# Value products ahead of both halves of the score products in an attention pipeline

**Trace summary.** How to read it: one execution, slowest core, us unless ns; L and a number is a source line. 1 busy time by engine, 2 the same in 40 slices (tenths; PEclk the granted TensorE clock), 3 DMA queues, 4 the chain that set the end, 5 groups by cost and what they waited for, 6 DMA issues and landing times. The chain is left out here.

```text
span 2301.9 us, 68105 instructions
## 1 busy us (share of the span) xinstructions
PE 2180.1 (95%) x23831; PEld 1945.6 (85%) x23831; DVE 1610.2 (70%) x3615; ACT 1346.2 (58%) x3104; POOL 927.9 (40%) x1956
## 2 busy tenths in 40 slices
PE   8699999999969999999969999999998899999998
PEld 4489999999958888888867999999997788888887
DVE  6388888888856767767765777777776565666664
ACT  1498888888853333333328878888885434333332
POOL 3267777777732333333331333333332222232221
PEclk9899999999989999999989999999998899999999
DMA  8100000000010000000120000000000101111111
GB/s 266 63 25 19 20 20 17 20 20 17 21 27 11 22 21 21 11 20 21 44 62 7 21 16 18 18 16 17 18 18 18 33 22 42 41 41 41 41 27 45
DMA packets 64135, 72.88 MB, mean 32 GB/s; under 512 B 6986, under 2 KB 62366, under 8 KB 64032
## 3 DMA queue, kind: packets, MB, share of 16 engines
q1 hardware_dynamic: 63456, 70.91, 10.9%
q10 hardware_dynamic: 576, 0.59, 0.1%
HBM read 60.56 MB, written 10.91 MB: 31 GB/s over the span
## 5 line engine op out<-in xcount | busy, mean ns | idle before, releaser
L1327 PE MATMUL mg_yp<-w_hi,mg_h_hi 128*128 128x288 f32 x1152 | 346.1, 300 | 20.4 <-DVE mg_upd L1222 18.2
L1233 DVE CAST mg_h_hi<-mg_hid 128x512 fp32r<-128x512 f32 x288 | 133.5, 464 | 315.0 <-ACT mg_hid L1296 295.8
L1281 ACT ACTIVATE mg_x_hi<-mg_xs 128x256 fp32r<-128x256 f32 x128 | 53.5, 418 | 503.8 <-DVE mg_xs L170 503.8
L1329 PE MATMUL mg_yp<-w_hi,mg_h_lo 128*128 128x288 f32 x1152 | 340.4, 296 | 0.0
L1328 PE MATMUL mg_yp<-w_lo,mg_h_hi 128*128 128x288 f32 x1152 | 339.5, 295 | 0.0
L1159 POOL TENSOR_TENSOR mg_x_lo<-mg_xs,mg_x_hi 128x256 fp32r<-128x256 f32 x128 | 94.4, 738 | 462.7 <-ACT mg_x_rest L1283 462.7
L1327 PEld LDWEIGHTS mg_yp<-w_hi,mg_h_hi 128*128 128x128 f32 x1152 | 217.1, 188 | 53.3 <-DVE mg_upd L1222 27.8
L1296 ACT ACTIVATE mg_hid<-mg_hp,b 128x512 f32<-128x512 f32 x288 | 189.2, 682 | 124.7 <-PE mg_hp L1318 123.2
L1312 PE MATMUL mg_hp<-mg_x_hi,w_hi 128*128 128x512 f32 x576 | 238.7, 414 | 4.5 <-ACT mg_x_rest L1283 4.5
L1313 PE MATMUL mg_hp<-mg_x_hi,w_lo 128*128 128x512 f32 x576 | 227.2, 394 | 0.0
L187 POOL TENSOR_TENSOR rs<-ve,mhalf 128x1 f32 (+1 forms) x192 | 140.7, 733 | 211.6 <-DVE ve L181 200.7
(11 more groups left out here) (180 smaller groups left out, 5740.4 us busy)
## 6 DMA issues: line engine op xcount, KB each, us to landing
at_gate<-gate SPq DMA_DIRECT2D x256, 72.0 KB, 2.6
mg_gate<-gate SPq DMA_DIRECT2D x64, 288.0 KB, 4.2
x<-in_x SPq DMA_DIRECT2D x8, 1152.0 KB, 13.6
out_x<-x SPq DMA_DIRECT2D x16, 576.0 KB, 5.1
mod_wm<-in_mod_w SPq DMA_DIRECT2D x4, 864.0 KB
w_lo_raw<-in_fc_w SPq DMA_DIRECT2D x6, 432.0 KB, 5.2
w_lo_raw<-in_fc_w SPq DMA_DIRECT2D x4, 576.0 KB, 4.2
wqkv_rest<-qkv_rows SPq DMA_DIRECT2D x128, 6.8 KB
```

The costliest lines, as they stand in the source:

```text
L1327: pe.matmul(dst, h_hi[:, r, cols], w2_hi[:, m, :], start=(m == 0), stop=False)
L1329: last = pe.matmul(dst, h_lo[:, r, cols], w2_hi[:, m, :], start=False, stop=(m == MT - 1))
```

**Starting point.**

| | before |
|---|---|
| median of 3 runs | 2303.6 us (2294.66 to 2306.4) |
| the profiled execution's own time | 2303.66 us |
| its span | 2301.9 us |
| TensorE matmul busy | 2180.1 us (95%) |
| VectorE busy | 1610.2 us (70%) |
| ScalarE busy | 1346.2 us (58%) |
| GpSimd busy | 927.9 us (40%) |
| mean granted TensorE clock | 0.979 of full |
| TensorE busy from 1320 to 1820 us, mostly attention of layer 1 | 481.64 us of 500 |

**Task.**

```python
qkv = (ln(x) * (1 + scale) + shift) @ w_qkv + b_qkv      # 288 -> 864
q, k, v = split_heads(qkv)                               # 16 heads of 18
q, k = ln(q, g_q), ln(k, g_k)                            # layer 0 only
attn = softmax(einsum('bhqd,bhkd->bhqk', q, k) * 18 ** -0.5)
o = einsum('bhqk,bhkd->bhqd', attn, v)
x = x + gate * (o @ w_proj + b_proj)
# then: x = x + gate2 * (gelu(modulated_ln(x) @ w1 + b1) @ w2 + b2)
```

**Modification.** The call that emits the even half of the score products is moved from in front of the value products to behind them, in the turns of both layers. The odd half follows it at once. Every wait stays with its own group of products. No product is added or left out.

```diff
@@ layer 0 @@
                         if within(i, T):
                             vacated(i, ("prT1e", 1, 5), ("kTe", 1, 3), ("xs", 1, 1))
                             x_up(i, u % 2)
-                        if within(i - 3, T):
-                            scores_even(i - 3)
                         if within(i - 5, T):
                             weighted(i - 5, (u - 5) % TURN)
                         if within(i - 3, T):
+                            scores_even(i - 3)
                             scores_odd(i - 3)
@@ layer 1 @@
                         if within(i, T):
                             vacated(i, ("kTe", 1, 2), ("prT1e", 1, 4), ("xs", 1, 1))
                             x_up(i, u % 2)
-                        if within(i - 2, T):
-                            scores_even(i - 2)
                         if within(i - 4, T):
                             weighted(i - 4, u)
                         if within(i - 2, T):
+                            scores_even(i - 2)
                             scores_odd(i - 2)
```

**Predicted.** The prediction took TensorE's program order as the bound; 0.09 us gained behind the input transposes and 0.14 to 0.15 lost between the halves gave +0.06 us a tile, times 128 about +8 us: 2312 us, range 2296 to 2332.

**Outcome.** Slower: a run takes 1.1% more time than it did.

The changed kernel took 2327.8 us (median of 6 runs, 2324.65 to 2333.16) against 2302.5 us for the kernel before (6 runs, 2294.66 to 2306.4). The ratio is 1.0114, with a 95% interval of 1.0094 to 1.0135: 25.3 us, or 1.1%, slower. The profiled execution took 2327.51 us, with a span of 2325.7 us; that of the kernel before had a span of 2301.9 us.

A forecast was written before the change was run, and what follows sets the result against it.

The forecast's parts named there:

- within 0.5%: Outcome class for the whole kernel: time within 0.5% of the kernel before, given chance 0.47.
- slower: Outcome class for the whole kernel: slower by over 0.5%, given chance 0.41.
- the seam behind the input transposes: Last input transpose to the next group: 0.20 us falls to 0.11 with value products following, a gain of 0.09 a tile.
- the seam between the halves: Even to odd half: waiting for the even half's writes costs 0.30 us against 0.16 removed, a loss of 0.14 to 0.15.
- the path and the wait that it named: TensorE's program order is the path; the odd half waits until all the even half is written, formerly covered by value products.
- what bounds the stage: Middle of layer 0: TensorE, busy 400.00 of 400.00 us, so any gap added or removed counts in all 128 tile visits.
- nothing but the seams between groups would change: In each turn no work is added or removed, only seams between groups change; other engines' waits hardly move.
- The seam that was removed: Last even product to first value product in the old order, put at 0.16 us.
- The prediction's reverse case: Even-odd seam only 0.20 us, the wait overlapping with row-group changes; each tile gains 0.05 us, kernel 2297 us.

**Why the prediction was wrong.**

The prediction put 2312 us, +8, as likeliest and held "within 0.5%" for somewhat more likely than "slower". The kernel took 2327.8 us, 25.3 more; the range of 2296 to 2332 held it, the centre and the favoured class did not. Its sum had two terms for each tile: -0.09 us at the seam behind the input transposes and +0.15 at the seam between the halves, +0.06 together and 8 us over 128 tile visits. Both terms were wrong in size; the path and the wait that it named were right.

**Main cause.** The odd half of the score products waits on a semaphore until the even half is complete. Before, the value products (1.06 us) stood between them and covered that wait; now nothing does. From the first even product to the first odd one are 0.86 us, where the value products used to start after 0.62. These 0.24 us come in every one of 128 tile visits (four had them before), and turns settle at 8.81 and 8.80 us where they had 8.58 and 8.57. Adding one such uncovered wait to the kernel in its old order cost 29.6 us (2333.1 against 2303.5), with the same 0.86 us and the same steady turns. With the odd half reading the even half's rows, the kernel took 2327.7 us with the wait and 2298.6 without it, 29 us less.

**Right: what bounds the stage, and where to look.** TensorE had no idle time in layer 0 before, so a gap in its order lands in the time, 1 to 1 in steady turns. That nothing but the seams between groups would change was right too: all other distances in a turn are the same to 0.01 us in layer 1 and to a few hundredths in layer 0.

**Wrong size: the seam between the halves.** The prediction put it at 0.30 us from the start of the last even product to that of the first odd one, and it is 0.38 (0.22 of the product's own and 0.17 idle, before rounding 0.217 and 0.165). It took the product's 0.22 us and added what ScalarE had needed, which starts 0.04 us after a modelled end, and a guess for the issue. TensorE waiting for its own product starts 0.17 us after the modelled end. The seam that was removed, 0.16 in the prediction, is 0.15. The kernel before had shown that price itself: in the first turns of each layer there are no value products, the halves are adjacent, and the trace has 0.85 us from one to the other with 0.17 of idle time. The view of the score tile, one line of which the prediction quoted, lists these waits further down: four, 0.7 us in all. An estimate was used where a measurement stood.

The Trainium skill, page "Perfetto Trace Analysis", section "Tensor Engine Instruction (MATMUL, LD_WEIGHTS)", says that the end which the profiler gives for a matmul is estimated, and that the acknowledgement from PSUM and the semaphore's way come after it. The 0.17 us behind the modelled end agree with that in kind; the page gives no length for it.

**A saving that wasn't there: the seam behind the input transposes.** The prediction gave the change 0.09 us a tile, as transposes and value products both use all 128 rows and were to follow each other in 0.11 us. They follow in 0.20 us, just as the even half did, so equal rows were not enough. Which property of the value products costs the 0.09 us isn't shown: the last input transpose has 32 columns of weights (128*32 in the trace), the value products have 64, and no run varied only that. Both errors pointed the same way: the terms were -0.09 and +0.15, and the measured ones 0.00 and +0.24.

The Trainium skill, "TensorEngine Tiling (Array Packing)", section Key Properties, says that changing the tiling mode, not just the tile, drains TensorE. This case's traces agree in kind: products inside a group of scores follow in 0.015 us (64 of them and one seam to the next group in 1.09 us), two halves of the same kind with no wait between them are 0.04 us apart, and about 0.15 us pass from the last product of one kind of group to the first of the other.

**The rivals.** It isn't the change of row groups between the halves: with both halves on the same rows and the wait kept, the kernel took 2327.7 us and showed the same 0.86 us. Nor is it that the value products come early or the even half late: with both halves in front of the value products, layer 1 had the same turn of 8.80 us. That order took 2364.0 us all the same. In layer 0 such shifts do matter, since ScalarE is nearly as long as TensorE there (347.55 and 392.58 us busy in 400): that order delayed the value products and so ScalarE, and added 0.76 us to the turns in the middle of layer 0 where the change added 0.21; and of the 0.39 us a turn that the missing wait freed, layer 0 kept 0.23 there, since the qkv products then waited for ScalarE. The prediction's reverse case, in which the wait overlaps with the change of row groups and the kernel takes 2297 us, is out by the first of these runs.

**What stays open.** How the 0.17 us divide between completion, the semaphore and the new issue wasn't separated. The steady turns alone would give 29 us and the spans differ by 23.8; the rest lies in first turns and in stretches of half the granted clock that fell at different places in the two executions, and these weren't separated either. Covering the wait with four transposes instead of value products removed it, but in layer 1 these transposes met a wait of their own for VectorE (0.47 us), so that no run shows the value products at their new place with everything covered.

**What to carry to other kernels.**

Where an engine waits on its own semaphore, the work between producer and wait is part of the design: moving it out can expose the whole round trip. On TensorE here that cost 0.24 us each time beyond the seam that would be there anyway, and as many times as the loop runs. Before estimating such a seam, look for a turn in which the order is already the new one, at the pipeline's start or end; its start times give the price. And before a difference between two executions is put down to the order of the program, look at the granted clock of the turns that differ. Whatever is moved in as cover must be ready at that moment itself, and what is moved later delays its readers: two of the orders tried here met new waits in that way, and ended 44 and 61 us above the kernel before, where the change itself cost 25.

**What the runs showed of the hardware.**

- TensorE, waiting for its own last score product, starts the next one 0.38 us after that product's start: 0.217 us of duration and 0.165 us behind the modelled end (medians). It is the same before score products (changed kernel) and before transposes (a second wait in the old order), and the same with and without a change of row groups.
- From the last input transpose (128 rows, 32 columns) to the value products (128 rows, 64 columns) there is the same 0.20 us as to the score products on 32-row groups, and as from full-width transposes to score products (where four of them stood between the halves). From the transposes of `o`, of the same two shapes as the input's, to full-width qkv products the starts are 0.03 us apart, and the second qkv product comes 0.28 us after the first, where such products otherwise follow in 0.20.
- With no wait, and both halves on the same rows, the 64 recorded score products run on at 0.015 us each, with 0.04 us from half to half.
- With a granted clock of 0.50 (the lower level, 1.2 GHz) the qkv products of 432 columns start 0.36 us apart (1230.90 and 1231.26 us in the kernel before), with 1.00 they start 0.20 us apart (305.00 and 305.19).
